# Sending the rows of maxima from ScalarE's queue instead of SyncE's, with a new order of all steps

**Profile.** One profiled execution on the slowest core, in us unless ns is written; L12 is line 12 of the kernel. 1 busy time (PEld: TensorE's weight loads), 2 busy tenths in 40 slices (PEclk: granted clock), 3 DMA queues, 4 the chain that ended last, 5 costly groups with the idle time before them and its releaser, 6 DMA issues.

```text
span 1146.5 us, 24379 instructions
## 1 busy us (share of the span) xinstructions
PE 1008.6 (88%) x9564; PEld 791.2 (69%) x9564; DVE 720.2 (63%) x1968; ACT 673.9 (59%) x1453; POOL 341.0 (30%) x566
## 2 busy tenths in 40 slices
PE   5477959987999799999999798879999989998988
PEld 4245646666678567778876666746888778876977
DVE  6565764965947885766854756595557657455443
ACT  4354645564565645864776377347675748566543
POOL 6122322323522512342431115032333343201321
PEclk9696979999999999999999979999999999999998
DMA  3625055155164515345455515514353371642322
GB/s 112 226 71 182 29 143 153 39 158 127 41 150 157 122 27 125 66 119 123 114 130 167 127 35 118 181 55 99 89 157 70 82 166 45 157 94 69 98 86 71
DMA packets 46738, 125.53 MB, mean 109 GB/s; under 512 B 12704, under 2 KB 17824, under 8 KB 46368
## 3 DMA queue, kind: packets, MB, share of 16 engines
q1 hardware_dynamic: 35104, 86.21, 28.8%
q0 software_dynamic: 11520, 37.76, 11.3%
HBM read 59.44 MB, written 13.11 MB: 63 GB/s over the span
## 4 chain that ended last, share of the span: by engine, by line
PE 48%; DVE 20%; DMA 12%; ACT 8%; SPq 8%; issue 3%; POOL 1%; POOLq 0%; ACTq 0%; DVEq 0%
PE bank L1284 8%; PE bank L1297 8%; DVE t_negmax L1664 8%; DMA t_pair<-in_pieces 5%; SPq L806 5%; ACT t_probs L1478 4%; PE bank L1169 4%; PE bank L1348 3%; DMA t_slot1k<-t_stage_hi 3%; PE bank L1132 3%; DMA t_slot0q<-t_page 3%; DVE t_negmax L1663 3%; PE bank L1195 2%; SPq L780 2%; PE bank L1306 2%
## 5 line engine op out<-in xcount | busy, mean ns | idle before, releaser
L1478 ACT ACTIVATE t_probs<-bank 128x512 f32<-128x512 f32 (+1 forms) x512 | 254.7, 599 | 82.6 <-PE bank L1157 58.7
L1664 DVE TENSOR_REDUCE t_negmax<-bank 128x2 f32<-128x512 f32 x384 | 243.9, 684 | 57.7 <-PE bank L1132 49.4
L1528 ACT ACTIVATE t_page<-bank,t_resident 128x256 f32<-128x256 f32 x288 | 131.6, 479 | 155.7 <-PE bank L1290 135.9
L1284 PE MATMUL bank<-t_page,t_pair 128*128 128x256 f32 x576 | 177.7, 403 | 19.1 <-DMA t_pair<-in_pieces 19.1
L1767 DVE TENSOR_TENSOR t_page<-bank,t_page 128x256 f32<-128x256 f32 x248 | 100.8, 423 | 139.6 <-ACT t_page L1528 134.9
L1297 PE MATMUL bank<-t_pair,t_page 128*128 128x128 f32 x1152 | 157.6, 278 | 1.3 <-ACT t_page L1528 0.3
L1297 PEld LDWEIGHTS bank<-t_pair,t_page 128*128 128x128 f32 x1152 | 143.4, 192 | 13.2 <-DVE t_page L1767 4.6
L999 POOL DMA_DIRECT2D t_pair<-in_pieces x144 | 79.9, 557 | 187.8 <-PE bank L1297 185.3
L889 POOL TENSOR_TENSOR t_rstd<-t_ve,t_minus_half 128x2 f32<-128x2 f32 x80 | 56.4, 708 | 246.7 <-DVE t_ve L1595 157.0
L1290 PE MATMUL bank<-t_CS,t_pick 128*128 128x256 f32 x248 | 120.7, 486 | 0.0
L1284 PEld LDWEIGHTS bank<-t_page,t_pair 128*128 128x128 f32 x576 | 93.7, 200 | 30.6 <-DMA t_pair<-in_pieces 22.4
(11 more groups left out here) (160 smaller groups left out, 1726.3 us busy)
## 6 DMA issues: line engine op xcount, KB each, us to landing
t_pair<-in_pieces POOLq DMA_DIRECT2D x144, 256.0 KB, 3.6
t_slot1q<-t_stage_hi SPq DMA_DIRECT2D x128, 128.0 KB, 2.5
t_slot1k<-t_stage_hi SPq DMA_DIRECT2D x128, 128.0 KB, 2.6
t_slot1q<-t_stage_lo SPq DMA_DIRECT2D x64, 128.0 KB, 2.5
t_slot1k<-t_stage_lo SPq DMA_DIRECT2D x64, 128.0 KB, 2.6
hold<-t_stage_hi SPq DMA_DIRECT2D x28, 256.0 KB
t_slot0q<-hold SPq DMA_DIRECT2D x12, 512.0 KB, 4.8
t_slot0k<-hold SPq DMA_DIRECT2D x12, 512.0 KB, 5.8
```

Source lines behind the costliest of these rows:

```text
L1284: ins = pe.matmul(dst[:, 0:S], expert(b, m, e)[:, 0:C], page(b, "xT", (1, 6)[m])[:, :], start=True, stop=True)
L1478: return act.activation(probs[inst("probs", b, a, h // 4)][:, h % 4, 0:n], bank(b, "sb", a, h)[:, 0:n], ACT.Exp, scale=scale)
L1528: return act.activation(page(b, "G", m, e)[:, :], bank(b, "eu", m, e)[:, 0:S], f, bias=col(bias, e, 1))
L1664: return dve.tensor_reduce(to[:, 0:T, x], src[:, :].rearrange("p (t n) -> p t n", t=T), AX.X, ALU.max, negate=True)
```

**Timings so far.**

- median of 3 runs: 1155.07 us (1146.19 to 1156.89)
- profiled execution, own time: 1148.22 us
- profiled execution, span: 1146.5 us
- TensorE matmul busy: 1008.6 us (88%)
- VectorE busy: 720.2 us (63%)
- ScalarE busy: 673.9 us (59%)
- GpSimd busy: 341.0 us (30%)
- mean granted TensorE clock: 0.955
- chain that ended last, by engine: PE 48%, DVE 20%, DMA 12%, ACT 8%, SyncE's queue 8%, issue 3%

**Task.**

```python
x = x + _L0_xattn_ref(_layernorm(x), ctx, ...)   # 16 heads of 8: causal attention + attention on ctx
x = x + _L0_ffn_ref(_layernorm(x), ...)          # 15 experts, top 3, and a shared one
x = x + _L1_xattn_ref(_layernorm(x), ctx, ...)   # two blocks: 16 heads of 32, then an MLP
x = x + _L1_ffn_ref(_layernorm(x), ...)          # 64 small experts, top 8, and two shared ones

# each attention:
att = jnp.einsum('bhqd,bhkd->bhqk', q, k) * scale
y = jnp.einsum('bhqk,bhkd->bhqd', jax.nn.softmax(att, axis=-1), v)
```

**Change tried.** The step `rows` is planned on ScalarE and its DMAs are issued there; the function is otherwise the same. Several constants of the scheduler are changed with it (offsets, corrections, the share of busy time in the scheduler's own picture of the clock, and the preference of TensorE to stay with one kind of step), so the order of steps on every engine is another.

```diff
-OFFSETS = [0, 8239, 24478, 40717, 56957, 75196, 88435, 96675]
-BIAS = {"r3": -2000, "vc": 5000, "rstd": -1000, "half": -12000, "pk": -8000, "hi": 5000, "ge": -1000, "tx": 9000, "stack1": 1000,
-        "back0": -17000, "w0": 7000, "yt": -3000, "ed": -8000, "mask": 1000, "r1": -4000, "pq": 3000, "nm": 8000, "lns": 8000,
-        "ea": -3000, "lnp": -3000, "dl": -8000, "r2": -8000}
+OFFSETS = [0, 9239, 25478, 41717, 57957, 76196, 89435, 95675]
+BIAS = {"r3": -2000, "vc": 5000, "rstd": -1000, "half": -12000, "pk": -8000, "hi": 8000, "ge": -1000, "tx": 9000, "stack1": 4000,
+        "back0": -17000, "w0": 7000, "yt": -3000, "ed": -5000, "dh": 1000, "mask": 1000, "r1": -1000, "pq": 3000, "eg": 1000,
+        "nm": 8000, "lns": 8000, "ea": -3000, "lnp": -3000, "dl": -3000, "r2": -8000, "causal": 4000, "pair": -5000,
+        "lo": -1000, "load": -8000, "mt": -3000, "dn": 5000, "li": 3000, "weights": -8000}
-BUSY = 0.38
+BUSY = 0.30
-STICK = 2000
+STICK = 1000
@@ chain
-        add("SP", "rows", (a, g), issue * 570, [("ml", (a, g))], give=[("page", ("mhl", a, g))], late=1300 if a < 2 else 200)
+        add("ACT", "rows", (a, g), issue * 570, [("ml", (a, g))], give=[("page", ("mhl", a, g))], late=1400 if a < 2 else 200)
@@ sync
-            def rows(b, a, g):
-                ...
@@ scalar
+            def rows(b, a, g):
+                for s, v in still(act, "ml", b, a, g):
+                    act.wait_ge(s, v)
+                m = page(b, "mhl", a, g)
+                if a < 2:
+                    s, _ = at("rows", b, a, g)
+                    for x in (0, 1):
+                        dst = strips_of(b, a)[0][24 + x:P:32, 2 * g:2 * g + 2, :]
+                        act.dma_start(dst.bitcast(F32), m[32 * x:32 * x + 8, :]).then_inc(s, 16)
+                    return
+                for half in (0, 1):
+                    k = inst("slot1", b, a - 2, 2 * g + half)
+                    for x in (0, 1):
+                        dst = slot1[0][k][KROWS + x:KROWS + x + 1, :, :]
+                        src = m[32 * x + 4 * half:32 * x + 4 * half + 4, :]
+                        act.dma_start(dst.bitcast(F32), src).then_inc(s_rows1[k], 16)
```

More of the change, by code:

```diff
@@ L828, in store @@
                 sp.dma_start(dram_o[b], x_of(b)[:, :, :]).then_inc(s_stored[inst("X", b)], 16)
-            play("SP", dict(load=load, weights=weights, out0=out0, back0=back0, stack1=stack1, rows=rows, store=store))
+            play("SP", dict(load=load, weights=weights, out0=out0, back0=back0, stack1=stack1, store=store))
             for b in range(NB):
@@ L1528, in ea @@
                 return act.activation(page(b, "G", m, e)[:, :], bank(b, "eu", m, e)[:, 0:S], f, bias=col(bias, e, 1))
-            play("ACT", dict(tc=tc, cc=cc, dl=dl, hi0=hi0, hi=hi, v0=v0, v=v, mh=mh, ex=ex, vc=vc, ybc=ybc, sc=sc, ge=ge, rx=rx, cshi=cshi,
+            def rows(b, a, g):
[14 more added lines that the diff above has]
+                        act.dma_start(dst.bitcast(F32), src).then_inc(s_rows1[k], 16)
+            play("ACT", dict(rows=rows, tc=tc, cc=cc, dl=dl, hi0=hi0, hi=hi, v0=v0, v=v, mh=mh, ex=ex, vc=vc, ybc=ybc, sc=sc, ge=ge, rx=rx, cshi=cshi,
                              ea=ea))
```

**Predicted.** The prediction took TensorE and the hand-overs between engines as the bound. 20 us off the path less 10 to 12 us on ScalarE made about 9 us net; 5 us more from the new order gave 1141 us, range 1113 to 1172.

**After the run.** Run time went up by 2.0%.

| | before | after |
|---|---|---|
| median | 1154.13 us | 1173.28 us (1166.70 to 1177.15, 4 runs) |
| profiled execution, own time | 1148.22 us | 1177.15 us |
| profiled execution, span | 1146.5 us | 1175.4 us |
| TensorE matmul busy | 1008.6 us | 1042.4 us |
| span less TensorE busy | 137.9 us | 133.0 us |

The changed kernel is slower: the medians lie 19 us apart, and the estimated ratio of the times is 1.0205, with a 95% interval of 1.0163 to 1.0247. So it is slower by about 2%; whether by more or less than 2% is not settled.

What follows compares the result with a forecast made beforehand.

Steps and rivals of the forecast that it cites:

- Bound by TensorE and its hand-overs: Whole kernel: TensorE busy 88% of the span, hand-overs between engines keeping it idle for the other 138 us.
- The gain from layer 0's rows: Layer 0's second scores: rows on another queue land in about 2 to 3 us, giving back some 15 us, perhaps 1 more.
- Freed SyncE: Stacking transfers: SyncE stops waiting for VectorE ahead of them; TensorE waits 14.0 us for these, 4 us counted as gain.
- The cost on ScalarE: ScalarE issues all 192 row transfers, 109 us; 8% of that, 9 us, on the path, taken as 10 to 12.
- The prediction's own way to the other side: Layer 1's grouped issues delay exponentials: TensorE pays half of 109 us, gets 20 back, about 1190 us; slower by over 1%: 0.25.
- The new order: All steps reordered: could move some 15 us either way; batches spread at other offsets, so a gain of 5 us.

**Why the prediction was wrong.**

The forecast was 1141 us, 9 us gained through the queue and 5 us through the order, and the kernel took 1173.28 us, a ratio of 1.0205 (1.0163 to 1.0247) to before. The main cause is that the 128 row transfers of layer 1 were given to ScalarE. With old constants and all steps planned anew, the kernel was at 1.0013 of before with these on SyncE and at 1.0349 with them on ScalarE (layer 0's on ScalarE in both), a difference of 3.4%, or 36 to 39 us; the new constants brought that down to the measured 1.0205. In the old order, kept step for step, moving them as well as layer 0's cost 1177.45 - 1139.15 = 38 us. With the new constants, a kernel with all rows planned and issued on SyncE was at 1.0002, so there too the whole loss came with the move; the two layers were not taken apart there.

**Bound by TensorE and its hand-overs: right as far as it went, without the clock.** The prediction split the span into TensorE's 88% busy and 138 us of idle time, and took the busy time as fixed. In the profiles the idle time after the change was 133.0 us, and the busy time had grown from 1008.6 to 1042.4 us with the granted clock going from 0.955 to 0.927; over all executions the clock has an estimated 11 to 17 us of the loss and idle time 5 to 7. With the queue alone changed it was the other way about: the clock had about 5 us and idle time 20; with the order alone changed it had 22 and idle time 10. One stretch of the kernel with only the queue changed, around layer 1's first group, shows both forms: ScalarE was held 2.48 us by four issues, TensorE waited 2.56 us for a copy, and the clock then fell from 1.00 to 0.50, so that four matmuls took 1.77 us in place of the 1.03 they took with layer 1's rows on SyncE. The Trainium skill's "TensorE: Matmul & The Clock Gate", section "HAM oscillation — how this bites in real kernels", describes this shape for waits on DMAs, a wait between bursts after which the next burst runs slow; the trace agrees in this stretch, where the wait was for a copy. That holding the clock up would remove the loss was not tried.

**The gain from layer 0's rows, "some 15 us" and 1 more: near in size, in good part by luck, as the mechanism was only half right.** Moving these 64 transfers alone gave 1139.15 us against 1154.40, a gain of 15 us that already pays for their issues, and TensorE's waits for these rows fell from 28.2 to 14.9 us. But the reason given was a queue of their own, on which the two long waits in the chain, 11.49 and 9.01 us, would each fall to 2 or 3 us. With all rows on ScalarE and the order kept, the second was still 8.79 us. The first fell to 4.22 us; there SyncE, no longer held by the first rows, issued its 3.6 MB of weights at 9 us in place of 34 us, out of the way of the rows. That explanation rests on the issue times in the two traces and was not run by itself. The Trainium skill says under "Issuing engines are not separate DMA queues" in "DMA: Bandwidth & Descriptors" that DMAs of all issuing engines interleave on the same DMA engines; the wait that stayed at 8.79 us, with these engines busy for 0.80 of the time around it, agrees.

**Freed SyncE, "4 us": the wait did shorten, its worth was not isolated.** The prediction took SyncE, rid of the rows, to stack layer 1's operands earlier. TensorE's wait for stacked keys went from 14.0 to 4.8 us in the changed kernel. With only the queue of all rows changed it was 9.9 us, beside a loss of 25 us; with only layer 0's rows moved it stayed at 14.2.

**The cost on ScalarE, "10 to 12 us": the step that failed.** The durations were right: 581 and 546 ns measured for 573 and 556 taken. The price was not. The 109 us for all 192 issues were weighted by the 8% share that ScalarE had of the chain that ended last, before the change. That share says what ScalarE costs where it stands now; blocks of four issues in front of copies that TensorE waits for make a path of their own. In the old order, ScalarE and its queue rose to 19% of the chain, and the 128 x 0.580 = 74 us of issues of layer 1 cost 38 us of time, one half. So the move of the queue, forecast to gain 9 us, lost 25 us with the order kept (1177.45 us against 1152.16). The prediction's own way to the other side, half of the issues paid and 20 us back, was nearer: a loss of 35 us, 1190 us in all.

**The new order, "a small further gain" of 5 us: failed.** The new constants alone, with SyncE issuing, changed nothing (1.0002, 0.9974 to 1.0030). With all rows on ScalarE they gave back 17 to 19 us, 1192.48 to 1173.28. But the order planned around the issues on ScalarE stays slow when they are taken away: with all rows back on SyncE it took 1184.64 us, and with only layer 1's back 1176.54 us, where the old order takes 1139.15 us with that same split. Part of this, some 11 us by TensorE's waits, is new waiting with the rows in SyncE's queue; the rest stays with the order, and which steps carry it is open. A new plan can also move the time by 1% without any of this: with layer 0's rows on ScalarE and layer 1's on SyncE the kernel was at 0.9879 of before in the old order and at 1.0013 in one planned for that split.

**What to carry to other kernels.**

Price an issue on a compute engine by what stands behind it in that engine's order and who waits for that, not by the engine's idle time or by its share of the chain. Move only the transfers that are waited for: here 64 of 192 gained 15 us, and the 128 for which TensorE had waited only 2.5 us in all cost 38. When a change moves work and makes the order anew, separate the two by freezing the order first: here undoing the move in the new order did not bring the time back.

**What the runs showed of the hardware.**

- Issuing four small transfers of 4 KB each held ScalarE for 2.48 us, and ScalarE did no other work for 2.13 us before the next copy. The Trainium skill says under "Issuing engines are not separate DMA queues" in "DMA: Bandwidth & Descriptors" that the time to initiate a DMA "is usually small relative to the DMA itself". For these transfers it is not small: the undisturbed rows took 1.7 us to land, and three issues of 0.58 us take as long.
- Busy time of an unchanged set of 9564 matmuls varied between 1008.6 and 1042.4 us among the profiles of nine kernels. Less (1 - granted clock) x span it is 957 us before, 957 us after and 954 to 964 us in all nine.
- The wait for one small transfer was almost as long when the transfer had a queue of its own: 8.79 us in place of 9.01, with the 16 DMA engines busy for 0.80 and 0.81 of the time.
